# Gated cross-attention with top-1 experts: the order of VectorE's head, the owner of two weight splits, and the queueing of the experts' weight loads

### What is the reference?

```python
def attention(hs, at, mask):                    # hs = layernorm(x); at: (32, 1444, 256)
    q, k, v = proj(hs, Wq, bq), proj(at, Wk, bk), proj(at, Wv, bv)
    scores = clip(einsum('bhsd,bhtd->bhst', q, k) / 4, -50, 50)
    probs = softmax(clip(where(mask, scores, -1e4), -50, 50))
    probs = probs / (probs.sum(-1) + 1e-8)
    delta = clip(residual_scale, 0, 0.3) * (merge(einsum('bhst,bhtd->bhsd', probs, v)) @ Wo.T + bo)
    return layernorm(delta) * gamma + beta
x = x + tanh(g_xattn) * attention(layernorm(x), ctx, mask)
def experts(h):                                 # h = layernorm(x)
    top2 = top_k(h @ router_w.T, 2)
    e, weight = top2.idx[0], softmax(top2.vals)[0]
    return weight * (silu(h @ gate_w[e].T) * (h @ up_w[e].T)) @ down_w[e].T
x = x + tanh(g_ffn) * experts(layernorm(x))
```

### What was edited?

- VectorE's head takes one block of x after the other; the masks come after the fourth block's halves, the gates and the value bias go into batch 0 (units 2 and 5). The waits on one count of all parameters become waits on the query bias, the masks and the key and value weights, each by itself. The ones beside the values are set at the start.
- The key and value weights are split by GpSimd, after the five roots.
- The context banks are cleared by a VectorE memset, not by four matmul calls on zeros.
- The fourth context chunk is loaded ahead of the experts' weights. Those come in eight groups (a gate-and-up piece with a down piece), the first after the fourth chunk, the others one behind each chunk load of batches 1 and 2. GpSimd splits them group by group: 0 and 1 in batch 0, 2 to 5 in batch 1, 6 and 7 in batch 2, whose GpSimd work is taken out of the loop for this.

```diff
 # SyncE
-            for c in range(1, CPB - 1):
+            for c in range(1, CPB):
                 sp.wait_ge(at_lo, c)
                 load_chunk(0, c)
...
             sp.wait_ge(w_cleared, 1)
...
-            for k in range(NGU):
-                load_part(k, sources(k)[0])
-            sp.wait_ge(at_lo, CPB - 1)
-            load_chunk(0, CPB - 1)
-            later = [(k, part) for k in range(NGU, SPLITS) for part in sources(k)]
+            def load_group(i):
+                for k in (i, NGU + i):
+                    for lo, hi, at, n, src in sources(k):
+                        sp.dma_start(piece(k)[1][lo:hi, at:at + n].bitcast(F32), src).then_inc(w_loaded[i], 16)
+            load_group(0)
 
             def batch_loads(b):
                 zero_rows(b)
                 for c in range(CPB):
                     sp.wait_ge(at_lo, b * CPB + c)
                     load_chunk(b, c)
-                    if isinstance(b, int) and b == 1:
-                        for k, part in later[c::CPB]:
-                            load_part(k, part)
+                    i = (b - 1) * CPB + c + 1 if isinstance(b, int) else NGU
+                    if i < NGU:
+                        load_group(i)
 # GpSimd, after the roots of the five blocks
+            def split_key_value_weights():
+                pool.wait_ge(kv_loaded, 32)
+                nc.gpsimd.tensor_copy(wk_p[:, 0], w_raw2[:]).then_inc(w_split, 1)
+                nc.gpsimd.tensor_copy(wv_p[:, 0], w_raw3[:]).then_inc(w_split, 1)
+                pool.wait_ge(w_split, 2)
+                nc.gpsimd.tensor_tensor(wk_p[:, 1], w_raw2[:], wk_p[:, 0].bitcast(F32), ALU.subtract
+                                        ).then_inc(w_split, 1)
+                nc.gpsimd.tensor_tensor(wv_p[:, 1], w_raw3[:], wv_p[:, 0].bitcast(F32), ALU.subtract
+                                        ).then_inc(w_split, 1)
+            split_key_value_weights()
...
             pool.wait_ge(route_consts, 14)
-            split_weights(range(0, SPLITS // 2))
+            split_group(0)
+            split_group(1)
             stage_q(2)
             pool.wait_ge(gates_applied, 3)
             add_beta(0)
             add_beta(B - 1)
-            split_weights(range(SPLITS // 2, SPLITS))
-            with pool.Fori(2, B - 1) as b:
+            for i in range(2, 6):
+                split_group(i)
+            follow(0)
+            stage_q(3)
+            split_group(6)
+            split_group(7)
+            scatter(0)
+            add_beta(1)
+            with pool.Fori(3, B - 1) as b:
 # VectorE
+                    if p is None:
+                        if u == 2:
+                            apply_gates()
+                        if u == 5:
+                            spread_value_bias()
...
+            dve.memset(v_pair[:, :, :, :, HD:VW], 1.0).then_inc(pads_set, 1)
+            dve.memset(v_last[:, :, :, HD:VW], 1.0).then_inc(pads_set, 1)
             x_moments(0)
             x_moments(1)
             norm_x(0)
             split_query_weights()
+            place_query_bias()
             normed_lo(0)
             norm_x(1)
             x_moments(2)
-            dve.wait_ge(params_loaded, 16 * NPARAM)
-            place_query_bias()
-            split_key_value_weights()
-            x_moments(3)
             norm_x(2)
             normed_lo(1)
-            make_masks()
-            apply_gates()
-            x_moments(4)
+            x_moments(3)
             norm_x(3)
             normed_lo(2)
+            x_moments(4)
             norm_x(4)
+            normed_lo(3)
             split_first(0)
-            normed_lo(3)
+            make_masks()
+            normed_lo(4)
             split_first(1)
-            normed_lo(4)
-
-            dve.wait_ge(q_stored, KC * NBLK)
-            dve.memset(v_pair[:, :, :, :, HD:VW], 1.0).then_inc(pads_set, 1)
-            dve.memset(v_last[:, :, :, HD:VW], 1.0).then_inc(pads_set, 1)
+            dve.wait_ge(hst_lo, KC * NBLK)
+            dve.memset(ps[:, 2:4, :], 0.0).then_inc(ctx_cleared, 1)
+            dve.wait_ge(params_loaded, 16 * NPARAM)
             place_q(0)
             keys_first(0, 0)
             keys_second(0, 0)
             value_pair(0, 0)
-            spread_value_bias()
 # ScalarE: the gates' Tanh moves from ahead of the first stored queries to behind the third block's
 # TensorE
-            for half in range(2):
-                for part in range(2):
-                    pe.matmul(ps[:, 2 + half, part * D:(part + 1) * D], zeros[:, 0:P], zeros[:, 0:D], start=True,
-                              stop=True).then_inc(ctx_cleared, 1)
...
+            pe.wait_ge(ctx_cleared, 1)
```

More of the change, by code:

```diff
@@ L68 @@
 VW = HD + 1
-NPARAM = 8 + 3 + NKT
+NPARAM = 2 + 3 + 3
 NF = E * I // P
@@ L275, in build @@
         wo_loaded = sem("wo_loaded")
-        up_loaded = sem("up_loaded")
-        down_loaded = sem("down_loaded")
+        w_loaded = [sem(f"w_loaded{i}") for i in range(NGU)]
+        kv_loaded = sem("kv_loaded")
+        mask_loaded = sem("mask_loaded")
+        bq_loaded = sem("bq_loaded")
         w_cleared = sem("w_cleared")
@@ L398, in sources @@
             return found
-        NDOWN = sum(len(sources(k)) for k in range(NGU, SPLITS))
+        NPART = [sum(len(sources(k)) for k in (i, NGU + i)) for i in range(NGU)]
         def last_one(p):
@@ L420, in _ @@
             for dst, src in ((w_raw2, wk), (w_raw3, wv)):
-                sp.dma_start(dst[:], src).then_inc(params_loaded, 16)
+                sp.dma_start(dst[:], src).then_inc(kv_loaded, 16)
             load_x(3)
@@ L424, in _ @@
             for t in range(NKT):
-                sp.dma_start(mask_i[0:KEYS[t], t, :], mask_t[KOFF[t]:KOFF[t] + KEYS[t], :]).then_inc(params_loaded, 16)
+                sp.dma_start(mask_i[0:KEYS[t], t, :], mask_t[KOFF[t]:KOFF[t] + KEYS[t], :]).then_inc(mask_loaded, 16)
             def load_chunk(b, c):
@@ L578, in clear_weights, with split_group @@
                 nc.gpsimd.memset(w_db[:].bitcast(F32), 0.0).then_inc(w_cleared, 1)
[L580 to L585, removed]
+            def split_group(i):
+                pool.wait_ge(w_loaded[i], 16 * NPART[i])
+                for n, k in enumerate((i, NGU + i)):
                     hi, lo = piece(k)
                     nc.gpsimd.tensor_copy(hi, lo.bitcast(F32)).then_inc(w_hi, 1)
-                    pool.wait_ge(w_hi, k + 1)
+                    pool.wait_ge(w_hi, 2 * i + n + 1)
                     nc.gpsimd.tensor_tensor(lo, lo.bitcast(F32), hi.bitcast(F32), ALU.subtract).then_inc(w_lo, 1)
@@ L718, in place_query_bias @@
             def place_query_bias():
+                dve.wait_ge(bq_loaded, 16)
                 for half in range(2):
@@ L723, in place_query_bias @@
                                     ).then_inc(bq_ready, 1)
[L725 to L730, removed]
             def make_masks():
                 inv = 1.0 / float(np.sqrt(HD))
+                dve.wait_ge(mask_loaded, 16 * NKT)
                 for t in range(NKT):
@@ L1121, in _ @@
         def _(ac):
-            for dst, src in ((bq_twin, bq), (bk_sb, bk), (rw_sb, router)):
+            ac.dma_start(bq_twin[:], bq).then_inc(bq_loaded, 16)
+            for dst, src in ((bk_sb, bk), (rw_sb, router)):
                 ac.dma_start(dst[:], src).then_inc(params_loaded, 16)
@@ L1144, in _ @@
             normed_hi(0)
-            ac.wait_ge(params_loaded, 16 * NPARAM)
-            for k in range(2):
-                ac.activation(tg[:, k:k + 1], scal[:, k:k + 1], ACT.Tanh).then_inc(gates_ready, 1)
             ac.wait_ge(bq_ready, 2)
@@ L1150, in _ @@
                 store_queries(k)
+                if k == 2:
+                    ac.wait_ge(params_loaded, 16 * NPARAM)
+                    for n in range(2):
+                        ac.activation(tg[:, n:n + 1], scal[:, n:n + 1], ACT.Tanh).then_inc(gates_ready, 1)
             ac.wait_ge(mask_ready, NKT)
```

### Where does the old version spend its time?

The page is one execution under the profiler, slowest core; times in us unless marked ns, Lnnn a source line. Parts: engine busy times, 40 slices in busy tenths (PEclk is TensorE's granted clock), DMA queues, the critical chain, the costliest instruction groups (busy, mean ns, idle before and its releaser), DMA issues.

```text
span 1418.4 us, 64984 instructions
## 1 busy us (share of the span) xinstructions
PE 1346.0 (95%) x26488; PEld 1220.9 (86%) x26488; DVE 1165.7 (82%) x2401; ACT 957.6 (68%) x1046; POOL 436.1 (31%) x552
## 2 busy tenths in 40 slices
PE   4889999999999999999999999999999999996587
PEld 4778999998999999999999999999999999995586
DVE  7588888888888888888888888888888888886455
ACT  2466777777777777777777777777777777774454
POOL 3386233223322222222332222222222233211245
PEclk9999999999999999999999999999999999997698
DMA  6322222222222212222222222211222222210231
GB/s 185 130 81 83 78 68 78 78 65 77 78 67 77 71 47 75 75 78 67 78 78 64 78 78 67 78 59 56 78 75 70 74 78 71 71 41 5 65 97 61
DMA packets 72609, 105.46 MB, mean 74 GB/s; under 512 B 7463, under 2 KB 52882, under 8 KB 72563
## 3 DMA queue, kind: packets, MB, share of 16 engines
q1 hardware_dynamic: 67682, 97.79, 22.9%
q0 software_dynamic: 3584, 6.62, 1.5%
q10 hardware_dynamic: 1296, 0.41, 0.1%
HBM read 64.10 MB, written 41.60 MB: 75 GB/s over the span
## 4 chain that ended last, share of the span: by engine, by line
PE 89%; DVE 4%; DMA 2%; SPq 1%; issue 1%; ACT 1%; POOL 1%; POOLq 0%; ACTq 0%; DVEq 0%
PE ps L1285 44%; PE ps L1358 21%; PE ps L1379 19%; PE ps L1405 2%; DVE ex L808 1%; ACT ex L1187 1%; PE ps L1394 1%; DMA at_raw<-ctx_t 1%; PE ps L1500 1%; DMA mask_i<-mask_t 1%; PE ps L1517 1%; DVE hs L702 0%; PE ps L1388 0%; DVE hst_p L708 0%; PE ps L1400 0%
## 5 line engine op out<-in xcount | busy, mean ns | idle before, releaser
L1187 ACT ACTIVATE ex<-ps,m_bias,m_scale 120x1600 f32<-120x1600 f32 (+1 forms) x384 | 648.2, 1688 | 167.2 <-PE ps L1358 164.7
L808 DVE TENSOR_SCALAR ex<-ex 120x1600 f32<-120x1600 f32 (+1 forms) x384 | 389.3, 1014 | 108.0 <-ACT ex L1187 108.0
L1358 PE MATMUL ps<-qbd,kt_p 32*120 32x200 f32 (+1 forms) x9216 | 340.4, 278 | 6.5 <-ACT ex L1187 5.9
L1358 PEld LDWEIGHTS ps<-qbd,kt_p 32*120 32x120 f32 (+1 forms) x9216 | 273.9, 179 | 76.7 <-ACT ex L1187 35.5
L1285 PE MATMUL ps<-wv_p,at_p 128*120 128x256 f32 (+1 forms) x2304 | 323.5, 290 | 5.1 <-DVE kt_p L769 4.7
L1285 PEld LDWEIGHTS ps<-wv_p,at_p 128*120 128x120 f32 (+1 forms) x2304 | 285.3, 183 | 23.4 <-DVE kt_p L769 9.9
L1285 PE MATMUL ps<-at_p,wk_p 128*128 128x362 f32 x1536 | 304.4, 340 | 0.0
L1285 PEld LDWEIGHTS ps<-at_p,wk_p 128*128 128x128 f32 x1536 | 249.6, 189 | 13.1
L622 POOL DMA_INDIRECT rec_d<-rec,slot_u x32 | 46.5, 1453 | 673.8 <-DVE slot_u L939 622.4
L1379 PE MATMUL ps<-ex,v_pair 120*17 120x100 f32 x8192 | 199.7, 249 | 0.0
L1379 PEld LDWEIGHTS ps<-ex,v_pair 120*17 120x17 f32 x8192 | 180.0, 98 | 0.6 <-issue 0.4
(11 more groups left out here) (166 smaller groups left out, 1294.3 us busy)
## 6 DMA issues: line engine op xcount, KB each, us to landing
at_raw<-ctx_t SPq DMA_DIRECT2D x128, 361.0 KB, 3.0
rec_d<-zeros SPq DMA_DIRECT2D x32, 1040.0 KB, 5.8
recs<-rec_d SPq DMA_DIRECT2D x32, 130.0 KB, 2.1
x_all<-x SPq DMA_DIRECT2D x5, 640.0 KB, 10.7
x_in<-x SPq DMA_DIRECT2D x32, 100.0 KB
w_gu<-w_ffn SPq DMA_DIRECT2D x8, 352.0 KB, 5.5
rec_d<-rec,slot_u POOLq DMA_INDIRECT x32, 2.9
out<-y_out,dest POOLq DMA_INDIRECT x32, 2.5
```

The costliest lines, as they stand in the source:

```text
L808: dve.tensor_scalar(e, e, EXP_LO, EXP_HI, ALU.max, ALU.min).then_inc(clipped, 1)
L1187: ac.activation(ex[0:n, u % NE], sps[0:n], ACT.Exp, bias=column(m_bias, n, t, g), scale=column(m_scale, n, t, g)).then_inc(exped, 1)
L1358: last = pe.matmul(sps[0:n, i, m * HR * S:(m + 1) * HR * S], kt_p[rows, x_, c % 2, m, o:o + n], qbd[rows, y, m].rearrange("p h s -> p (h s ...
```

### What were the times without the change?

| | kernel before |
|---|---|
| median of three runs | 1421.16 us |
| the profiled execution | 1420.11 us |
| its span | 1418.4 us |
| mean granted TensorE clock | 0.978 |
| TensorE (PE) busy | 1346.0 us, 95% |
| VectorE (DVE) busy | 1165.7 us, 82% |
| ScalarE (ACT) busy | 957.6 us, 68% |
| GpSimd (POOL) busy | 436.1 us, 31% |

### What was predicted before the run?

TensorE was taken to bound the attention loop, so gains at its start reach the end almost whole: 4 + 1 + 7 = 12, less about 1 us, gives 11 us, so 1410 us, between 1406 and 1415.

### Faster or slower?

Run time stayed within half a per cent, down by 0.23%.

The changed kernel takes 1418.34 us (median of 14 runs, 1416.58 to 1420.86); the kernel before, run beside it, 1422.16 us. The ratio is 0.9977, with a 95% interval of 0.9969 to 0.9985: by it the kernel is 0.23% or about 3.3 us faster (the medians differ by 3.8 us), where 11 us were forecast. The changed kernel's runs fall into two groups: eight with a mean granted TensorE clock of 0.978 took 1416.6 to 1418.6 us, six with 0.974 or 0.975 took 1419.2 to 1420.9. The profiled execution took 1417.25 us, with a span of 1415.5 us against 1418.4.

What follows compares the result with a forecast made beforehand.

Steps and rivals of the forecast that it cites:

- the stall: Batch 0: fourth context chunk queued behind eight weight loads; loading it ahead removes the stall and slow clock, about 7 us.
- the value bias: Ahead of batch 0's first keys: moving this 2.72 us operation out of that stretch gains about 1 us.
- the price of the meetings in batches 1 and 2: Batches 1 and 2: weight splits that now meet VectorE cost about 1 us, taken off the gain.
- the strongest way to the other side: Three batches: GpSimd splits slow VectorE, TensorE waits a little over 1 us in each of twelve chunks; 1424 us, slower 0.03.
- the head: Before the first key projection: no wait for all parameters, no clearing matmuls; projection 3.5 to 5 us earlier, 4 summed.

### Why 11 us were forecast and 3.3 measured

**The main cause.** The time comes out only 3.3 us lower because GpSimd's splits of the experts' weights now hold up VectorE in batches 1 and 2, and TensorE waits for the keys that VectorE makes: these batches take 42.85 and 43.45 us where they took 40.39 and 38.68, which is 7.2 us of loss (6.1 us against a trace with the weights' loads and splits put back, 41.57 and 38.66). The splits are 32 operations, a cast and a subtraction for each of 16 weight pieces: before, 16 ran in batch 0 and 16 in batch 1; the change makes that 8, 16 and 8 in batches 0, 1 and 2. With 14 of them in batch 0 and 18 in batch 1, 12 of these behind the chain (the short VectorE operations that normalise the context sums of the batch before), and none in batch 2, batches 1 and 2 take 40.65 and 39.35 us and the kernel 1412.95 us, 0.61% under the one before against 0.23%.

**What was right, but for 1.6 us: the stall.** The forecast was that the fourth chunk, loaded ahead of the experts' weights, ends a stall in batch 0 worth about 7 us with the slow clock behind it, and that the value bias, moved, gives 1 us more. Batch 0 fell from 47.15 to 40.73 us, by 6.4 of these 8. With the old order put back it took 47.09. The value bias gave its share: the third scores of the batch start 6.13 us after the first, where it was 7.25. It takes 0.29 us at its new place; the 2.72 us at the old one were a meeting with GpSimd's memset (a meeting: a VectorE operation that begins while one of GpSimd runs). What is missing goes with a meeting too: in batch 0 the split of the fourth chunk takes 1.99 us for 0.90 beside GpSimd's weight splits, TensorE waits 1.59 us behind it, and the granted clock from 66 to 74 us is 0.79.

**The step that failed: the price of the meetings in batches 1 and 2.** The forecast took off "about 1 us for the weight splits that now meet VectorE in batches 1 and 2". It is 7.2 us. The kernel before already showed the price: its splits of the second half met the chain in batch 1, TensorE waited 2.75 us there, and that batch took 40.39 us against 38.43 later on. Spreading the splits took half of them out of batch 0, which has no context sums to normalise and nothing to route, and put them into batch 2, which has both; batch 1, which has the context sums, kept its number. The forecast named this mechanism as the strongest way to the other side, but as slowdowns spread over twelve chunks, where it is two waits of 4.0 and 2.9 us behind a chain of short operations, each followed by matmuls at a lower clock (18 value matmuls take 3.71 and 3.26 us there, 2.37 undisturbed).

**What a meeting costs.** In these traces a VectorE copy, cast or arithmetic operation on elements that has all its operands in SBUF, and begins while GpSimd runs a cast or a subtraction of the weight splits, ends its own time less 0.07 to 0.19 us after GpSimd's end: so in all 158 such cases up to 182 us in the seven traces. A step of 0.16 or 0.17 us took 1.26, 1.23 and 1.35 us, ending within 0.04 us of GpSimd's end; a clip of 0.98 us took 2.44 and ended 0.85 us after it. Not held were operations that read PSUM (key steps kept their 0.55 to 0.60 us) and the transposes of the context sums (0.70 us at 108.46, inside a subtraction of GpSimd that ran from 107.27 to 109.62). So the price goes by the number of VectorE's operations that run into GpSimd, hardly by their size, and chains of small ones (denominators, routing) pay most. The Trainium skill, "SBUF — State Buffer", section "SBUF: two separate sides", says that VectorE and GpSimd share one port pair by an exclusive lock that is held for a whole instruction, so that the other blocks. The trace agrees, with the ends above.

**The second miss: the head.** The forecast was 3.5 to 5 us for the first key projection: 4 us in the sum. In the profiled run it came 2.2 us sooner and the first scores 2.4, but with the head changed and the weights as before the kernel took 0.11% less (0.01% to 0.21%), or about 1.6 us. Up to the third block the forecast held (halves at 21.65, forecast 21.5, and four us sooner at the third). Then the last norm met GpSimd's key and value split and took 4.59 us, where 3.10 was reckoned as already the price of such a meeting. Taking that meeting away did not bring the time: with the split held until the norm was done the norm took 1.70 us, but the chunk split and the masks behind it took the delay (1417.56 us); with the split on VectorE the staging of queries met the norm (3.25 us, 1418.67 us). Both are within the scatter of the changed kernel. GpSimd has some 8 us of work on the key and value weights and the first queries there, and VectorE meets it somewhere.

Four traces with the same changed head start their first scores at 53.49, 55.01, 55.32 and 56.18 us. The spread goes with the granted clock: after TensorE's wait of 3.1 to 4.7 us at the fourth block it is 1.00, 0.83, 0.83 and 0.66 on average from 38 to 48 us, in that order, and the next twelve matmuls took 2.02, 2.35, 2.90 and 3.57 us. Why it falls to its lower level behind this wait in some runs and not in others stays open. The run whose head was traced at 1.00 is the one shown above, so its 2.4 us are the good case.

### What carries over to other kernels?

Work moved to GpSimd or along its queue has to be priced where it lands: count the VectorE copies, casts and elementwise operations on SBUF alone that it will meet, take each as waiting for the end of GpSimd's instruction, and see whether a step that TensorE needs (here the keys) stands behind them. Free time on GpSimd is not room; the room is a stretch in which VectorE has few such operations ahead of a step that TensorE needs, here batch 0 (at 1.6 us of wait in the changed kernel) and the second half of batch 1. And when a stall in one batch is removed by spreading its work over the next, take the lengths of those batches in the trace of before as a first price: a batch that already ran 2 us long, as batch 1 did, says that the meetings there cost time.

### What did the runs show of the hardware that was not expected?

- Operations on 128 x 16 and 100 x 8 elements, 0.16 to 0.17 us alone, take 1.23 to 1.35 us beside GpSimd, and the profile books the wait as VectorE's busy time, not as idle time: the page's 83% busy after (82% before) hides it. In batches 1 and 2 the list of what VectorE waits for does not name GpSimd.
- Not every meeting costs. The low half of a context chunk, a subtraction of two SBUF operands, took 0.91 us at 54.69 us, begun while GpSimd's 3.52 us memset ran, and 1.99 us beside GpSimd's subtractions. In the kernel before the same memset held a one-input operation, the value bias, for 2.72 us instead of 0.29. The Trainium skill, "SBUF — State Buffer", section "SBUF: two separate sides", says that an operation with two SBUF inputs is held only by a GpSimd operation that reads SBUF; these rows agree.
